# A vision tower on one core: VectorE applies the second normalisation, a score group and two copies change place

## The diff under test

The scaled copy xn2 moves from ScalarE (two activations) to VectorE (two tensor_scalar instructions, subtract the mean and multiply), and GpSimd makes the power alone, without the two small instructions of the shift. On TensorE b_group 2 (the scores of the third group of heads, for their maxima) goes from behind qk_sides to right behind the side parts of cp and v, ahead of f1; b_group 3 goes from behind d1 to right behind qk_sides. On VectorE the new apply_second stands behind max_b 2 and ahead of qk_sums, and max_b 3 with max_pairs goes ahead of gate_last and qk_rests. On ScalarE sums_out (the copies of the attention's sums to yT, which y1 reads) goes ahead of the experts' gate exponential.

```diff
@@ -112,7 +112,7 @@
 
 
 
-OWN = dict(norm=4, norm2=4, dev=2, dev2=2, max=6, fmax=4, comb=2, conv=2, gate=3, gate2=9, yn=1, top=2)
+OWN = dict(norm=4, norm2=4, dev=2, max=6, fmax=4, comb=2, conv=2, gate=3, gate2=9, yn=1, top=2)
 
 
 class Step:
@@ -523,7 +523,6 @@
         stat2 = sb("stat2", [TB, 2, 6])
         mv2 = sb("mv2", [TB, 2, 2])
         rstd2 = sb("rstd2", [TB, 2])
-        shift2 = sb("shift2", [TB, 2])
         vare2 = sb("vare2", [TB, 2])
         xnT = sb("xnT", [128, 2, T])
         xn2T = sb("xn2T", [128, 2, T])
@@ -637,7 +636,7 @@
 
             @block.gpsimd
             def _(pool):
-                own = {name: Order(pool, own_sem[name], OWN[name]) for name in ("dev", "dev2", "max", "fmax")}
+                own = {name: Order(pool, own_sem[name], OWN[name]) for name in ("dev", "max", "fmax")}
 
                 def deviation(st, stage, var, m, r, to, ready, done, apply, o):
 
@@ -652,8 +651,12 @@
                 def deviation_first(st):
                     deviation(st, NEXT, vare, mv, rstd, shift, "var_ready", "rstd_ready", "xn_ready", own["dev"])
 
-                def deviation_second(st):
-                    deviation(st, DE, vare2, mv2, rstd2, shift2, "var2_ready", "rstd2_ready", "xn2_ready", own["dev2"])
+                def power_second(st):
+
+                    wait_ready(pool, st, "var2_ready", DE)
+                    wait_ready(pool, st, "xn2_ready", DE, back=1)
+                    nc.gpsimd.tensor_tensor(rstd2[:, :], vare2[:, :], mhalf[:, :], ALU.pow
+                                            ).then_inc(sem["rstd2_ready"], 1)
 
                 def causal(st, stage, p, ready, done, first=0):
 
@@ -747,7 +750,7 @@
                     if full[C]:
                         causal_c(st, 1)
                     if full[DE]:
-                        deviation_second(st)
+                        power_second(st)
                     if full[F]:
                         causal(st, F, fprobs, "fexp", "fmasked")
                     if full[C]:
@@ -1059,18 +1062,18 @@
                             cp_side(b)
                         if full[A]:
                             v_side(b)
+                    if full[B]:
+                        b_group(st, 2)
                     if full[F]:
                         f1(st)
                     if full[A]:
                         qk_sides()
                     if full[B]:
-                        b_group(st, 2)
+                        b_group(st, 3)
                     if full[C]:
                         c_group(st, 2)
                     if full[DE]:
                         d1(st)
-                    if full[B]:
-                        b_group(st, 3)
                     if full[F]:
                         f2(st)
                     if full[C]:
@@ -1136,9 +1139,6 @@
                 def apply_first(st):
                     apply(st, NEXT, ha[:, st.slot(NEXT, 2)], rstd, shift, xn, "rstd_ready", "xnT_ps", "xn_ready")
 
-                def apply_second(st):
-                    apply(st, DE, h2[:, st.slot(DE, QUAD)], rstd2, shift2, xn2, "rstd2_ready", "xn2T_ps", "xn2_ready")
-
                 def project_f(st):
                     wait_ready(act, st, "fqk_ps", DE)
                     k = st.slot(DE, 2)
@@ -1226,8 +1226,6 @@
                         values_a(st)
                     if full[F]:
                         exp_f(st)
-                    if full[DE]:
-                        apply_second(st)
                     if full[A]:
                         highs(st)
                     if full[C]:
@@ -1249,9 +1247,10 @@
                     if full[DE]:
                         values_f(st)
                         cross(st)
-                        gate_exp(st, DE, 2, 1, "gmax_in", "gexp")
                     if full[C]:
                         sums_out(st)
+                    if full[DE]:
+                        gate_exp(st, DE, 2, 1, "gmax_in", "gexp")
 
             @block.vector
             def _(dve):
@@ -1451,6 +1450,15 @@
                     nc.vector.tensor_tensor(flat(h2[:, st.slot(DE, QUAD)]), W[0:TB, 1, 0:2 * D], flat(hr[:, st.slot(DE, 2)]), ALU.add
                                             ).then_inc(sem["h2_ready"], 1)
 
+                def apply_second(st):
+                    wait_ready(dve, st, "rstd2_ready", DE)
+                    wait_ready(dve, st, "xn2T_ps", DE, back=1)
+                    k = st.slot(DE, QUAD)
+                    for b in range(2):
+                        ins = nc.vector.tensor_scalar(xn2[:, b, :], h2[:, k, b, :], mv2[:, b, 0:1], rstd2[:, b:b + 1],
+                                                      ALU.subtract, ALU.mult)
+                    ins.then_inc(sem["xn2_ready"], 1)
+
                 def residual_last(st):
                     k = st.slot(F, 2)
                     n = st.image(F + 2)
@@ -1482,15 +1490,17 @@
                         norm_second_stats(st)
                     if full[B]:
                         max_b(st, 2)
+                    if full[DE]:
+                        apply_second(st)
                     if full[A]:
                         qk_sums(st)
+                    if full[B]:
+                        max_b(st, 3)
+                        max_pairs(st)
                     if full[F]:
                         gate_last(st)
                     if full[A]:
                         qk_rests(st)
-                    if full[B]:
-                        max_b(st, 3)
-                        max_pairs(st)
                     if full[F]:
                         combine(st)
                     if full[DE]:
```

## What the kernel has to compute

```python
h = tok(x) @ L0_tok_W + L0_tok_b                    # 64 x 196 x 192, with shifted and cropped copies of the image
h = h + attn(layernorm(h))                          # 12 heads of 16, causal softmax
h = h + ffn(layernorm(h))                           # "the second normalisation"

def _layernorm(x, axis=-1, eps=1e-05):
    m = jnp.mean(x, axis=axis, keepdims=True)
    v = jnp.var(x, axis=axis, keepdims=True)
    return (x - m) / jnp.sqrt(v + eps)

# ffn: gate = softmax(relu(x @ Wg1 + bg1) @ Wg2 + bg2), the two largest of three kept
#      three causal attentions of 64 columns; expert 0 has a convolution of width 3 over its queries
#      out = (attentions * gate) @ Wp + bp
```

## Baseline

| what | before |
|---|---|
| median of three runs | 1834.91 us |
| profiled execution: time, span | 1834.38 us, 1832.1 us |
| TensorE matmul busy | 1671.4 us (91%) |
| VectorE busy | 1213.8 us (66%) |
| ScalarE busy | 899.1 us (49%) |
| GpSimd busy | 848.0 us (46%) |
| mean granted TensorE clock | 0.972 |

### Profiler output for the unedited kernel

One profiled execution on the slowest core, in us unless ns is written; L12 is line 12 of the kernel. 1 busy time (PEld: TensorE's weight loads), 2 busy tenths in 40 slices (PEclk: granted clock), 3 DMA queues, 4 the chain that ended last, 5 costly groups with the idle time before them and its releaser, 6 DMA issues.

```text
span 1832.1 us, 46825 instructions
## 1 busy us (share of the span) xinstructions
PE 1671.4 (91%) x16884; PEld 1463.8 (80%) x16884; DVE 1213.8 (66%) x3943; ACT 899.1 (49%) x2113; POOL 848.0 (46%) x2318
## 2 busy tenths in 40 slices
PE   6999748999999999999999999999999999999986
PEld 6999646888888888888888888888888888888875
DVE  6411235777777777777777777777777777777743
ACT  0000024555565555555555556566555555556541
POOL 2000024555555555555555555555555555555531
PEclk9999868999999999999999999999999999999986
DMA  7777411222222222222222222222222222222200
GB/s 292 249 249 257 149 51 55 61 62 62 62 62 58 55 58 58 57 57 58 62 62 62 61 61 62 56 58 59 57 57 57 58 61 62 62 62 61 55 8 11
DMA packets 149103, 144.93 MB, mean 79 GB/s; under 512 B 19856, under 2 KB 143760, under 8 KB 144528
## 3 DMA queue, kind: packets, MB, share of 16 engines
q1 hardware_dynamic: 134736, 132.40, 24.5%
q10 hardware_dynamic: 14144, 9.64, 1.6%
HBM read 64.00 MB, written 19.27 MB: 45 GB/s over the span
## 4 chain that ended last, share of the span: by engine, by line
PE 50%; DVE 18%; ACT 8%; issue 5%; POOL 4%; DVEq 0%; POOLq 0%; ACTq 0%
PE Z L775 12%; PE W L775 12%; PE X L775 7%; PE W L848 6%; PE W L771 4%; PE Y L775 4%; DVE fq L1331 4%; ACT xn L1107 3%; PE W L924 3%; DVE conv_t L1324 2%; POOL rstd L647 2%; ACT yT L1104 2%; DVE stat L1265 2%; DVE h L1451 2%; ACT fq L1107 2%
## 5 line engine op out<-in xcount | busy, mean ns | idle before, releaser
L1290 DVE TENSOR_REDUCE mxb<-X 98x5 f32<-98x490 f32 (+1 forms) x512 | 291.5, 611 | 154.9 <-PE X L775 154.9
L1121 ACT ACTIVATE probs<-Y 98x490 f32<-98x490 f32 (+1 forms) x512 | 244.2, 529 | 187.2 <-PE Y L775 186.9
L647 POOL TENSOR_TENSOR rstd<-vare,mhalf 98x2 f32<-98x2 f32 x128 | 89.6, 700 | 338.7 <-DVE vare L1273 337.4
L666 POOL TENSOR_SCALAR_AFFINE_SELECT probs<-probs 98x294 f32<-98x294 f32 x512 | 217.7, 449 | 0.0
L663 POOL TENSOR_TENSOR hold<-mhalf 98x1 f32<-98x1 f32 x320 | 61.8, 193 | 287.0 <-ACT probs L1121 282.6
L775 PE MATMUL Z<-xnT,tables 128*96 128x196 f32 (+1 forms) x1024 | 164.1, 346 | 0.7 <-ACT xnT L1104 0.7
L1324 DVE TENSOR_SCALAR conv_t<-fq,convs 64x196 f32<-64x196 f32 x64 | 44.7, 698 | 172.8 <-ACT fq L1107 172.8
L775 PE MATMUL Y<-qstack,kstack 99*98 99x196 bf16 (+1 forms) x1536 | 146.3, 231 | 8.4 <-DMA qstack<-mT 4.8
L775 PE MATMUL X<-maskn,ident 98*98 98x294 bf16 (+2 forms) x704 | 139.5, 287 | 8.9 <-DMA qstack<-parts 6.0
L322 PE MATMUL Y<-weff,xts 128*128 128x192 f32 x768 | 132.8, 330 | 15.2 <-DVE weff L397 15.2
L775 PE MATMUL X<-kstack,qstack 96*98 96x196 bf16 (+1 forms) x1536 | 143.4, 229 | 0.0
(11 more groups left out here) (157 smaller groups left out, 3959.4 us busy)
## 6 DMA issues: line engine op xcount, KB each, us to landing
qstack<-parts SPq DMA_DIRECT2D x384, 73.5 KB, 2.7
kstack<-parts SPq DMA_DIRECT2D x384, 73.5 KB, 2.7
xts<-xt SPq DMA_DIRECT2D x24, 1152.0 KB, 5.4
ha<-h_tokens SPq DMA_DIRECT2D x64, 147.0 KB
hr<-h_tokens SPq DMA_DIRECT2D x64, 147.0 KB
out<-res SPq DMA_DIRECT2D x64, 147.0 KB
h_tokens<-hos ACTq DMA_DIRECT2D x96, 96.0 KB, 3.7
xts<-xe SPq DMA_DIRECT2D x8, 1152.0 KB, 5.4
```

The costliest lines, as they stand in the source:

```text
L647: o.mark(nc.gpsimd.tensor_tensor(r[:, :], var[:, :], mhalf[:, :], ALU.pow))
L666: nc.gpsimd.affine_select(out=own_blocks, in_=own_blocks, compare_op=ALU.is_ge, fill=0.0, base=0, pattern=[[0, E], [1, TB]], channel_multi ...
L1121: nc.scalar.activation(probs[:, g, bank, 0:USED[bank]], Y[0:TB, bank, 0:USED[bank]], ACT.Exp).then_inc(sem["cexp"], 1)
L1290: nc.vector.tensor_reduce(mxb[:, g, 5 * bank:5 * bank + blocks], X[0:TB, bank, 0:blocks * TB].rearrange("p (n j) -> p n j", n=blocks), AX_ ...
```

## Forecast, written ahead of the run

No engine full; a 23.8 us step loops through all, TensorE having least slack. 0.57 + 0.5 us gained, about 0.3 lost, 0.35 unusable: some 0.4 us a step, 26 us over 64 images; 1810 us, range 1784 to 1838.

## On the chip

Faster: a run takes 1.4% less time than it did.

The changed kernel takes 1807.83 us (median of four runs, 1806.27 to 1815.0) against 1835.03 us before; the ratio is 0.9855 with an interval of 0.9825 to 0.9886, or 27.2 us less, 0.42 us for each of the 64 images. The profiled execution is the slowest of the four, 1815.0 us with a span of 1813.3 us, so the traces show a little less of a gain than the medians.

The account below looks back on a forecast made before the run.

Parts of the forecast that it names:

- about 0.5 us of it back: TensorE's d1: of its 1.04 us wait for xn2, about 0.5 us a step is regained in the new order.
- should go nearly whole: TensorE's y1, first piece of a step: its 0.57 us wait nearly vanishes with ScalarE's copies ahead of the gate exponential.
- VectorE's tail: VectorE's end of a step hardly moves, so 0.35 us a step of the gain is not usable.
- 0.4 to 1.0 us for the pair of instructions: VectorE's new copy xn2: its two tensor_scalar instructions add 0.4 to 1.0 us in its tightest stretch.
- about 0.3 lost on ScalarE: ScalarE's next copies start 0.6 to 1.2 us later behind qkrest; 0.60 us of slack hides part, about 0.3 us lost.
- The fall to the other side: Copies take 0.715 us each, qkrest 1.2 us later, ScalarE bounds: 0.3 us a step more, about 1854 us; slower overall 0.16.

## Afterwards

### Why the kernel became faster, and what of the prediction held

**The main cause is the order of the score groups, which fills TensorE's wait for the second normalisation.** Before, d1 (the turning of xn2, the normalised copy) left TensorE's weights idle 43.7 us in 42 steps, 1.04 us a step, because xn2 goes from the residual through VectorE, GpSimd and ScalarE. The change does not bring d1 forward: it starts 4.24 us behind the side parts of the projections before and 4.29 us after. It puts a score group of 0.77 us, which needs nothing of that chain and stood behind d1, into the wait, and sets the group ahead of it earlier, so that its PSUM bank is read in time. With the score groups and their maxima in the new order and nothing else changed, ScalarE still making xn2, the kernel took 1812.5 us, 22.6 us less, where the whole change brings 27.2 us; and d1 waited no more. The prediction had this step, "about 0.5 us of it back" a step; the stretch from the side parts to d2 (the experts' projections of xn2) shrank from 7.44 to 6.83 us, so 0.61 us. Its reason was only partly right: it had both moved groups fill the wait, though one of them stood ahead of d1 already, and it counted the shift that falls off GpSimd among the causes, while the order alone ends the wait with the shift in place.

**The step that failed: that y1's wait "should go nearly whole" in the new kernel.** y1 is the first piece of a step on TensorE; it reads ScalarE's copies of the attention's sums, which the change sets ahead of the experts' gate exponential. y1's weights idled 0.57 us before and 0.46 us after. In the changed kernel it is VectorE's last residual, behind the gate pieces, that frees the PSUM bank y1 writes to: with that residual moved ahead of them the wait vanished, and the time did not fall (1811.5 us). The next bound is what VectorE does behind that residual: the experts' maxima, and behind them yn, the normalised sums, which TensorE turns soon after y1 and for which it then waited 0.19 us in 38 steps. These maxima started 0.40 us ahead of y1 before the change, 0.18 us ahead after it, together with y1 when only the copies were moved, and 0.17 us behind it with the residual moved; the way from y1 to the end of the side parts grew in the same order, 7.49, 7.62, 7.82 and 7.91 us. The prediction did name "VectorE's tail" and set 0.35 us a step aside for it. But with the copies of the sums first and nothing else the kernel took 1832.2 us, 3.4 us less, where 0.57 - 0.35 = 0.22 us a step would be 14 us. On top of the new order the same swap brought 13.9 us with ScalarE making xn2 and 16.8 us with VectorE making it, near the forecast. So the parts are no sum of separate terms, as the prediction had them.

**VectorE's copy is a loss.** The prediction had 0.4 to 1.0 us for the pair of instructions; it keeps VectorE busy for 28.8 / 43 = 0.67 us a step. It had "about 0.3 lost on ScalarE", for this copy and for the maxima that now stand ahead of qkrest (VectorE's remainder of q and k, for which ScalarE's later copies wait) together. With the copy put back on ScalarE and all else of the change kept, the kernel took 1798.5 us, so that the copy costs 9.3 us (ratios to the kernel before 0.9784, 0.9749 to 0.9819, and 0.9855, 0.9825 to 0.9886), 0.15 us a step. The way is the one forecast: with the copy qkrest ends 0.21 us later in a step, ScalarE's following copies too, and TensorE gets the turned comb, the experts' combined result, 0.2 us later. What the maxima ahead of qkrest cost by themselves no run takes apart; with the new order alone qkrest ends 7.47 us behind the side parts, where it was 7.01, and the turned comb 10.46 us, where it was 10.38. The best of these kernels is the change without the part that its name begins with.

**The fall to the other side** (1854 us, both copies held up behind GpSimd's selects and qkrest 1.2 us later) did not come: qkrest ended 7.68 us behind the side parts in place of 7.01, so 0.67 us later. But the new order was the condition. With VectorE's copy and the old order the kernel took 2019.1 us: d1 then waited 1.65 us a step, and behind that wait TensorE's granted clock was 0.51 to 0.77 for 7.5 us in 29 of 37 steps.

The forecast of 1810 us came close to 1807.8 us in part by luck, because the errors have opposite signs. In the steps compared d1's stretch gained 0.11 us more than expected, the stretch from d2 to y1 lost 0.15 us where 0.57 - 0.3 = 0.27 us of gain was expected, and the stretch behind y1 lost 0.13 us of the 0.35 us set aside. Put on one after another, the order, the copies of the sums and VectorE's copy of xn2 brought 22.6, 13.9 and -9.3 us, together the 27.2 us.

### What to carry to other kernels

When an engine with a fixed order waits for a chain through other engines, look first for pieces in its own list that depend on nothing in that chain and put them into the wait; a faster chain is the second choice. Ask of every wait which event would end it next: before the change the bank that y1 writes to came free 0.34 us ahead of the copies that it reads, and yn was ready 0.23 us ahead of its use, so that removing one wait alone moved it to the next. And try the parts of a change one by one, since one of three can be a loss that the others cover.

### What the runs showed of the hardware

TensorE's clock fell behind a short wait, but not behind each. With xn2 made by VectorE in the old order, TensorE's weights for d1 waited 1.65 us once a step, and the engine was busy in nearly all of the rest. The granted clock of the 7.5 us behind the wait was 0.51 to 0.77 in 29 of the 37 steps between 600 and 1600 us (0.54 in one of them), and 1.00 in the other eight, with the same wait ahead of them; the mean over the whole span was 0.893. Behind a wait of 1.04 us in a step of 23.8 us, in the kernel before, it stayed at 1.00 in all 42 steps. So the length of the wait does not decide alone, and what else does these runs do not show. In the Trainium skill, "TensorE: Matmul & The Clock Gate", Part 1, the clock has two levels, and recent activity decides between them; the trace agrees with the two levels (1.00 and 0.54 as the mean of a stretch).

VectorE and GpSimd slow each other where their pieces meet. The new order moved qkrest onto GpSimd's selects: it went from 0.971 us to 1.218 us, and the selects from 0.449 to 0.539 us in the mean; with the order alone qkrest takes 1.218 us too, so that VectorE's copy of xn2 has no part in it. Groups by form, 600 to 1600 us (count | busy us, mean ns | idle before), before:

```profile
L666 POOL TENSOR_SCALAR_AFFINE_SELECT probs<-probs 98x294 f32<-98x294 f32 x336 | 142.9, 449 | 0.0
...
L1304 DVE TENSOR_TENSOR qksum<-Z,tables 96x784 f32<-96x784 f32 x42 | 40.3, 960 | 0.0
...
L1314 DVE TENSOR_TENSOR qkrest<-qksum,parts 96x784 f32<-96x784 f32 x42 | 40.8, 971 | 7.1 <-ACT parts L1104 7.1
```

and after, where the first piece of the convolution, conv_t, has grown too (0.715 us before); the last row is VectorE's copy of xn2:

```profile
L669 POOL TENSOR_SCALAR_AFFINE_SELECT probs<-probs 98x294 f32<-98x294 f32 x340 | 175.2, 539 | 0.0
...
L1303 DVE TENSOR_TENSOR qksum<-Z,tables 96x784 f32<-96x784 f32 x43 | 41.4, 963 | 0.0
...
L1313 DVE TENSOR_TENSOR qkrest<-qksum,parts 96x784 f32<-96x784 f32 x43 | 52.4, 1218 | 0.0
...
L1323 DVE TENSOR_SCALAR conv_t<-fq,convs 64x196 f32<-64x196 f32 x43 | 39.6, 921 | 124.9 <-ACT fq L1110 124.9
...
L1458 DVE TENSOR_SCALAR xn<-h,mv,rstd 98x192 f32<-98x192 f32 x86 | 28.8, 376 | 0.0
```

qksum, of the same size but with one input in PSUM, kept its 0.96 us, though after the change it ran beside two of GpSimd's selects (0.84 us for the two in one step, as before). The Trainium skill, "SBUF — State Buffer", section "Who interferes with whom", has VectorE instructions with two inputs in SBUF contend with GpSimd's reads, and those with at most one not, outside the modes that use both ports; the trace agrees for qkrest and qksum. That conv_t, with a single input in SBUF, went from 0.715 to 0.921 us could be such a mode by that page; no run here isolates it.
